# Dividing the bank-sized transposes of an attention step into two pairs

## What was changed

For the uses of slot A that fill the bank in four blocks of 128 columns, and have no use of slot B in the step before, the filling is divided into two halves: blocks 0 and 1 are issued behind the first score and its partner of the maxima, blocks 2 and 3 at the old place behind the first part of PV. The wait for the bank goes with the first half, and the signal that the bank is full with the second. By the table this takes `ctxT` (steps 2, 6, 10 and 14) and `xnT` (step 0) of batches 0 and on; `qrot` and `krot` follow a use of slot B and stay whole.

```diff
+HALVED = ("xnT", "ctxT", "q", "qrot", "k", "krot")
...
+        def in_halves(b, s, u):
+
+            return b >= 0 and u[2] in HALVED and not (s and uses(b, s - 1, "B"))
...
-            def shared(b, u, d):
-                kind, rel = u[2], u[3]
-                n = use_no(b, kind, rel, d)
-                misc = bank(b, kind)
+            def wait_for_bank(b, kind, rel, n):
+
                 if kind == "qrot" and b == -2:
                     pe.wait_ge(rot_made, 1)
                 if b < 0 and kind in FIRST_BANK and kind != "xnT":
                     pe.wait_ge(misc_emptied, ORDER[(b, "xnT", 2)] + 1)
                 elif ORDER[(b, kind, rel)] > 0:
                     pe.wait_ge(misc_emptied, n)
+
+            def shared(b, u, d, half=None):
+                kind, rel = u[2], u[3]
+                n = use_no(b, kind, rel, d)
+                misc = bank(b, kind)
+                blocks = range(NT) if half is None else range(2 * half, 2 * half + 2)
+                if half != 1:
+                    wait_for_bank(b, kind, rel, n)
...
                 elif kind == "ctxT":
                     pe.wait_ge(ctx_copied, at(GROUPS * b + rel + 1, GROUPS, d))
-                    for qb in range(NT):
+                    for qb in blocks:
                         last = nc.tensor.transpose(misc[:, qb * P:(qb + 1) * P],
                                                    ctx_sb[:, qb * P:(qb + 1) * P], ident[:])
...
-                last.then_inc(misc_filled, 1)
+                if half != 0:
+                    last.then_inc(misc_filled, 1)
...
+                halved = [u for u in uses(b, s, "A") if in_halves(b, s, u)]
                 score(0)
                 maxima(0, 1)
+                for u in halved:
+                    shared(b, u, d, 0)
                 score(1)
                 maxima(0, 0)
                 values(0)
                 for u in uses(b, s, "A"):
-                    shared(b, u, d)
+                    shared(b, u, d, 1 if u in halved else None)
```

More of the change, by code:

```diff
@@ L495, in shared @@
                         pe.wait_ge(xn_made, at(b + rel + 1, 1, d))
-                    for t in range(NT):
+                    for t in blocks:
                         row = xn[:, t, :] if b + rel < B - LATE else rows[:, NT * (b + rel) + t, 0:D]
@@ L511, in shared @@
                     w = {"q": wqT, "qrot": wqr, "k": wkT, "krot": wkr}[kind]
-                    last = nc.tensor.matmul(misc[:], w[:], xnT[:], start=True, stop=True)
-                last.then_inc(misc_filled, 1)
+                    cols = slice(P * blocks[0], P * (blocks[-1] + 1))
+                    last = nc.tensor.matmul(misc[:, cols], w[:], xnT[:, cols], start=True, stop=True)
+                if half != 0:
+                    last.then_inc(misc_filled, 1)
             def late_rows():
```

## The program it belongs to

```python
xn = _layernorm(x, axis=-1)
x = x + _L0_attn_ref(xn, W_Q, W_K, W_V, W_O) + _L0_ffn_ref(xn, Wg, W1, W2, W3)
...
q = q * cos + _rotate_half(q) * sin
k = k * cos + _rotate_half(k) * sin
scores = jnp.einsum('bhqd,bhkd->bhqk', q, k) / math.sqrt(HEAD_DIM)
attn = jax.nn.softmax(scores, axis=-1)
ctx = jnp.einsum('bhqk,bhkd->bhqd', attn, v)
ctx = ctx.transpose(0, 2, 1, 3).reshape(B, L, D_MODEL)
return jnp.einsum('bld,ed->ble', ctx, W_O)
```

## The kernel as it stood

| | |
|---|---|
| median of 3 runs | 626.46 us |
| the profiled execution's own time | 621.42 us |
| its span | 619.7 us |
| TensorE (PE) busy | 562.0 us, 91% |
| VectorE (DVE) busy | 479.5 us, 77% |
| ScalarE (ACT) busy | 417.6 us, 67% |
| GpSimd (POOL) busy | 251.1 us, 41% |
| 130 to 180 us of the span: PE, DVE, ACT busy | 47.89, 43.10, 38.21 us of 50 |
| L600, PV: matmuls, busy | 2048, 164.3 us |
| L484, ctxT transposes: matmuls, busy | 128, 20.9 us |
| granted clock of TensorE in the profiled execution | 0.971 |

### One profiled run, no edit

The page is one execution under the profiler, slowest core; times in us unless marked ns, Lnnn a source line. Parts: engine busy times, 40 slices in busy tenths (PEclk is TensorE's granted clock), DMA queues, the critical chain, the costliest instruction groups (busy, mean ns, idle before and its releaser), DMA issues.

```text
span 619.7 us, 14486 instructions
## 1 busy us (share of the span) xinstructions
PE 562.0 (91%) x4959; PEld 295.9 (48%) x4960; DVE 479.5 (77%) x872; ACT 417.6 (67%) x791; POOL 251.1 (41%) x399
## 2 busy tenths in 40 slices
PE   4569999999999998889999999997999999999885
PEld 2223332432332332233233333335999999999422
DVE  7998898798788889999988898996545445454684
ACT  2333878787886785677687788887666566665694
POOL 4261007006204400712686586763444444444420
PEclk9755999999999999999999999999999999999999
DMA  6454552760671465145047228312222222221582
GB/s 193 126 112 104 105 114 65 142 115 5 155 124 41 105 119 98 39 108 102 32 116 147 71 58 170 107 37 62 66 61 64 64 64 60 65 63 53 143 222 64
DMA packets 64045, 58.22 MB, mean 94 GB/s; under 512 B 7100, under 2 KB 59836, under 8 KB 62636
## 3 DMA queue, kind: packets, MB, share of 16 engines
q1 hardware_dynamic: 59672, 48.63, 35.1%
q0 software_dynamic: 4320, 8.89, 4.8%
HBM read 28.78 MB, written 28.32 MB: 92 GB/s over the span
## 4 chain that ended last, share of the span: by engine, by line
PE 63%; ACT 13%; DVE 13%; issue 5%; DMA 2%; SPq 1%; POOL 1%; ACTq 0%
PE ps L654 15%; PE ps L600 13%; PE ps L565 12%; ACT probs L734 10%; PE ps L666 8%; DVE negm L966 7%; PE ps L512 4%; PE ps L484 2%; PE ps L578 2%; ACT ctx_sb L790 1%; PE ps L649 1%; PE ps L508 1%; PE ps L479 1%; PE ps L491 1%; DMA q_st<-mrow 1%
## 5 line engine op out<-in xcount | busy, mean ns | idle before, releaser
L734 ACT ACTIVATE probs<-ps 128x512 f32<-128x512 f32 x512 | 279.7, 598 | 92.6 <-PE ps L565 88.1
L966 DVE TENSOR_REDUCE negm<-ps 128x2 f32<-128x1024 f32 x256 | 308.8, 1221 | 35.0 <-PE ps L578 27.3
L578 PE MATMUL ps<-k_st,q_st 48*128 48x512 bf16 x512 | 170.8, 402 | 7.7 <-DVE negm L966 7.7
L565 PE MATMUL ps<-q_st,k_st 51*128 51x512 bf16 x512 | 170.5, 388 | 6.7 <-DMA q_st<-mrow 0.9
L600 PE MATMUL ps<-probs,v_st 128*32 128x256 f32 x2048 | 164.3, 393 | 10.0 <-ACT ctx_sb L790 4.7
L654 PE MATMUL ps<-xn,probs 128*118 128x128 f32 x852 | 104.7, 272 | 0.0
L1308 POOL DMA_INDIRECT results<-v_stage,y_to x71 | 68.2, 960 | 86.8 <-DVE v_stage L1138 84.5
L565 PEld LDWEIGHTS ps<-q_st,k_st 51*128 51x128 bf16 x512 | 39.5, 93 | 128.8 <-ACT probs L734 94.2
L654 PEld LDWEIGHTS ps<-xn,probs 128*118 128x118 f32 x852 | 98.4, 182 | 0.0
L1145 DVE TENSOR_TENSOR parts<-rest,ps 118x384 f32<-118x384 f32 x71 | 39.3, 554 | 75.4 <-PE ps L654 68.6
L600 PEld LDWEIGHTS ps<-probs,v_st 128*32 128x32 f32 x2048 | 41.2, 108 | 90.3 <-issue 83.0
(11 more groups left out here) (153 smaller groups left out, 470.0 us busy)
## 6 DMA issues: line engine op xcount, KB each, us to landing
terms<-parts SPq DMA_DIRECT2D x32, 192.0 KB
q_st<-terms SPq DMA_DIRECT2D x14, 384.0 KB, 5.8
k_st<-terms SPq DMA_DIRECT2D x14, 384.0 KB, 9.4
slots<-blank SPq DMA_DIRECT2D x12, 387.0 KB, 6.9
xt<-slots SPq DMA_DIRECT2D x71, 64.5 KB, 1.8
terms<-parts SPq DMA_DIRECT2D x32, 128.0 KB
w_sb<-in_w SPq DMA_DIRECT2D x16, 176.0 KB
x_sb<-in_x SPq DMA_DIRECT2D x8, 256.0 KB, 4.8
```

The costliest lines, as they stand in the source:

```text
L565: nc.tensor.matmul(score_bank(b, s, j), k_st[par][own, h // 2, kb * P:(kb + 1) * P], q_st[par][own, h // 2, :], start=True, stop=True).the ...
L578: last = nc.tensor.matmul(ps_m[:, 2 * half + hh, :], q_st[mb][own, 2 * mg + pr, qb * P:(qb + 1) * P], k_st[mb][own, 2 * mg + pr, :], start ...
L734: nc.scalar.activation(probs[:, n % 8, :], score_bank(b, s, j), ACT.Exp, scale=float(HD) ** -0.5).then_inc(probs_made, 1)
L966: nc.vector.tensor_reduce(negm[:, g % 2, qb, 2 * pr:2 * pr + 2], ps_m[:, 2 * half:2 * half + 2, :], axis=AX.X, op=ALU.max, negate=True).th ...
```

## Measured

The kernel now needs 2.1% more time.

The kernel after took 639.64 us (median of 6 runs, 639.05 to 641.13) against 626.88 us (median of 6 runs, 622.67 to 629.86): a ratio of 1.021 with a 95% interval of 1.0179 to 1.0241, so it is slower by some 13 us.

What follows compares the result with a forecast made beforehand. The pace was set by a loop in which TensorE, ScalarE and VectorE hand score banks to one another. 28 x 0.55 is 15 us lost, less 1 us from xnT and perhaps 1 or 2 from DMA waits: 639 us, range 630 to 646.

Steps and rivals of the forecast that it cites:

- the delay of the second score: ctxT step: transposes waiting for the mrow copy make the second score start near 151.03 instead of 150.18.
- that of the third: Same ctxT step: the third score starts near 152.22 instead of 151.67, 0.55 us late.
- The release: Shared bank in a ctxT step: transposes start 0.16 us after the mrow copy ends, 150.74 after 150.58.
- the loop sets the pace: Steps where TensorE, ScalarE and VectorE hand score banks to one another: 28 of 32 ctxT uses, 0.55 us each, 15 us.
- the 1 us that was to come back: Divided xnT uses, with no mrow copy before them: may return 1 us.
- the place ahead of the second score as a hole: TensorE waits there for the last exponential of the step before; two transposes, about 0.29 us, move into it.
- the 618 us named for the other side: If mrow were mostly copied, transposes fill the hole: third score 0.25 us earlier, 32 times; faster by over 1%: 0.09.
- Waits for the DMA that brings the maxima back: Waits for the maxima's DMA may absorb another 1 or 2 us of the loss.

## Looking back

### Why the prediction was right, and which of its terms were off

**The main cause, and the forecast of it.** The prediction said that the pair of context transposes (ctxT) moved ahead of the second score of a step would wait each time for ScalarE to copy the transposed maxima (mrow) out of the bank that both use, and hold that score back. This is what happened: TensorE's matmuls, which had never waited for mrow ahead of ctxT, waited 28 times, 14.4 us in all (its weight loads 0.4 us before, 22.9 us after), and the median rose from 626.88 to 639.64 us. Moving only the wait, with all transposes left where they were, took 639.77 us; dividing with the copy made earlier, so that nothing waits, took 629.07 us against 627.7 us for the same early copy without the division. The late bank is the cause, shown from both sides; by the steps the wait itself makes up about three quarters of the loss, 0.45 of 0.60 us.

The Trainium skill, in "TensorE: Matmul & The Clock Gate", Part 2, step by step, says that TensorE pulls only weight loads ahead and that matmuls stay in program order. The trace agrees: the second score, whose operands and bank were ready (before, it started 0.46 us after the first), started 1.27 us after it, behind the waiting transposes.

**The size of a step.** For one such step the prediction took 0.85 us for the delay of the second score and 0.55 us for that of the third. Measured in the same step: 0.81 us (1.27 less 0.46) and 0.59 us (2.53 less 1.94). This closeness is partly luck, as errors of opposite sign lie in it. The release was taken as 0.16 us after the copy and took 0.05 us in the timeline of the kernel after (156.31 to 156.36); two transposes were taken as 0.29 us, half of the four's 0.59, and took 0.37 us from their start to the next score (156.36 to 156.73). Divided, the four hold TensorE for twice 0.37, 0.74 us, in place of 0.59. That is the 0.15 us by which a step of the change (0.60 us) is dearer than the wait alone (0.45 us).

**The count and the total.** Of the 32 ctxT uses 28 were said to lie where the loop sets the pace, at 0.55 us each, 15 us in all. The wait is listed 28 times, but not in the 28 steps that lie ahead of the experts: two of those lost nothing, since VectorE was late there, and two steps behind the experts lost 0.60 and 0.91 us instead. The 28 steps that waited lost 17 us together, and the stretch of attention ahead of the experts, with 26 of them, grew by 15.1 us. That the forecast of 639 us came within 1 us of the median is luck in part: the steps cost some 2 us more than the sum had, the 1 us that was to come back did not, and the medians are only 12.8 us apart. The medians also compare runs of unlike granted clock: 0.968 to 0.971 in the kernel after, 0.955 to 0.968 in 25 runs of the kernel before. At 0.968 three runs of the kernel before took 622.82, 623.23 and 625.15 us and two of the kernel after 640.18 and 641.13 us, on the mean 17 us apart, as the steps say.

**The term that was wrong.** The other divided transposes (xnT, of the normed rows of a later batch, in six steps), which have no such copy before them, were to return 1 us. They returned nothing: with xnT alone divided the kernel took 628.95 us against 627.1 us (ratio 1.003, 0.9992 to 1.0067), and the step took 3.06 us in place of 2.98. The step that failed is the reading of the place ahead of the second score as a hole that two transposes fit into. The idle time read there, 0.36 us, stands in the row of a weight load; the matmuls have none marked at that place. In an xnT step the second score started 0.39 us after the first; moved between them, the transposes could start only 0.32 us after the first (155.79 to 156.11) and held the second back to 0.69 us. The hole covered 0.07 us of their 0.37, and taking two transposes from behind the first product with V gave back only 0.22 us (0.59 less 0.37). The same misreading stands behind the 618 us named for the other side: with the wait gone, by the early copy, the second score came 0.69 in place of 0.48 us after the first, the hole covered 0.16 us, and dividing brought nothing.

**What was to absorb some of it.** Waits for the DMA that brings the maxima back were to take up 1 or 2 us. The wait for it ahead of a score fell from 0.9 us to none for the matmuls and from 3.2 to 0.8 us for the weight loads, which would fit. But the matmuls' wait was 2.5 us with xnT alone divided and 3.0 us with the wait alone moved, so it differs as much between runs for other reasons, and whether anything was absorbed stays open.

### What to carry to other kernels

Before work is moved forward into an engine's idle time, look up who still holds the buffer that it writes: on an engine that runs in program order the wait moves with the work, and holds back everything behind it, here a score that needed nothing of that bank. A wait that costs nothing where it stands (0.4 us in the whole kernel before) may be covered by the work ahead of it, and its price appears only when that cover is gone. The Trainium skill, in "Perfetto Trace Analysis", Optimization Strategy, says that a gap that repeats on the engine that should be busy can mean that SBUF or PSUM has no room for the next tile. The 28 gaps here, 0.51 us on the mean (14.4 us over 28), agree in that they wait for the one bank that the transposed maxima and the transposed context share; no run here gave them a bank each, and emptying the bank earlier was enough to remove the gaps.

A piece of work cut in two costs more than the whole where something else is put between the parts: 0.74 us in place of 0.59 here. A hole must cover more than that surplus of 0.15 us before it is worth filling: where it covered 0.07 us a step lost 0.08, and where it covered 0.16 us a step came out even.

Look for a hole in the rows of the instructions that would fill it. Idle time of the weight loads (0.36 us here) was not idle time of the matmuls.

### What was not expected of the hardware

The kernel before scatters by 1.3% (25 runs, 622.82 to 631.06 us), and its times go, on the whole, with the mean granted clock of TensorE: the two shortest runs, 622.82 and 623.23 us, had 0.968, the longest, 631.06 us, 0.955. One place where the clock differs between the profiles is the change from attention to experts; that the scatter of the kernel before arises there is not shown. In the profile of the kernel after, TensorE was busy 2.45 us of a 5 us window there, and in the next window its granted clock was 0.68, between its levels of 1.2 and 2.4 GHz; in the profile of before it was busy 2.17 us of 5 at the same place, and the clock stayed at 1.00. The profiles of the four experiments each have a window of 0.50 to 0.81 there, so that of before, whose 621.42 us are less than any timed run of its kernel took, is the exception. Windows of the kernel after (span of the window, busy time of PE, PEld, DVE, ACT and POOL, granted clock, DMA share, GB/s):
```profile
440.00:445.00 5.00, 2.45 (x26) 0.92 (x18) 2.67 (x4) 3.64 (x8) 0.80 (x1) 0.98 0.30 76
445.00:450.00 5.00, 5.00 (x32) 5.00 (x33) 1.50 (x6) 3.27 (x5) 0.00 (x0) 0.68 0.15 34
450.00:455.00 5.00, 5.00 (x48) 5.00 (x47) 2.71 (x12) 3.01 (x5) 1.92 (x2) 1.00 0.25 66
```
The slow window did 32 matmuls where the next did 48. The windows of the kernel before at the same place:
```profile
425.00:430.00 5.00, 2.17 (x18) 2.01 (x19) 1.34 (x6) 3.93 (x7) 0.00 (x0) 1.00 0.29 71
430.00:435.00 5.00, 5.00 (x48) 5.00 (x47) 2.78 (x11) 3.35 (x6) 1.22 (x2) 1.00 0.18 50
```
Of the 19.7 us between the two profiled spans 15.1 us lie in attention, from the first ctxT transpose to the experts, 1.7 us ahead of it (76.10 less 74.40) and 2.9 us behind it (195.3 less 192.4). Of these 2.9 us the two ctxT steps behind the experts account for 1.5 us (0.60 and 0.91), which the moved wait costs, too; the slow window is part of the other 1.4 us. What decides between a fall and none at that place stays open.
